# A transformer layer on eight cores: another order of the attention blocks on the first core of each pair, and two projection tiles moved from the start stage into the filling stream

### What is the reference?

```python
# x: (4, 2048, 2048) float32, 16 heads of 128, hidden size 8192
xn = layernorm(x)
q, k, v = split(xn @ w_atten.T)            # then RoPE on q and k, per head
att = softmax(where(causal, q @ k.T / sqrt(128), -inf))
s   = (att @ v) @ w_proj.T
h   = silu(xn @ w_gate) * (xn @ w_up)
h   = h where |h| is among the 2 largest of its 4 neighbours, else 0
x   = x + s * silu(h @ w_down)
```

### What does the change do?

On the first cores the block order within a head becomes 0, 1, 2, 4, 5, 6, 7, 3, 8, with PSUM banks to suit. The units k2 and q2 of group 0, head 0 (32 matmuls of 384 columns) are no longer the last two of the start stage; they are the first two of the filling stream, ahead of v3 and v4. The second cores' program is the same.

```diff
-        self.order = [0, 1, 4, 5, 6, 7, 2, 3, 8] if self.ahead else list(range(self.nb))
-        self.banks = [[0, 2, 0, 3, 0, 2, 0, 2, 0], [3, 0, 2, 0, 2, 0, 2, 0, 1]] if self.ahead else [[0] * self.nb] * 2
+        self.order = [0, 1, 2, 4, 5, 6, 7, 3, 8] if self.ahead else list(range(self.nb))
+        self.banks = [[0, 2, 0, 3, 2, 0, 2, 0, 0], [3, 0, 2, 0, 0, 2, 0, 2, 1]] if self.ahead else [[0] * self.nb] * 2
...
-            late = ["v3", "v4"]
+            late = ["k2", "q2", "v3", "v4"]
...
         self.start = []
         for i in range(self.nln):
             self.start += [("x", i)] + after.get(i, [])
-        if not p:
-            self.start += ["k2", "q2"]
```

### What did one profiled run look like?

One profiled execution on the slowest core, in us unless ns is written; L12 is line 12 of the kernel. 1 busy time (PEld: TensorE's weight loads), 2 busy tenths in 40 slices (PEclk: granted clock), 3 DMA queues, 4 the chain that ended last, 5 costly groups with the idle time before them and its releaser, 6 DMA issues.

```text
span 2220.2 us, 41255 instructions; the slowest of 8 cores (2147.8 to 2220.2 us)
## 1 busy us (share of the span) xinstructions
PE 2153.6 (97%) x14592; PEld 1357.3 (61%) x14640; DVE 854.8 (39%) x1543; ACT 658.2 (30%) x1442; POOL 136.7 (6%) x260
## 2 busy tenths in 40 slices
PE   4899999999999999999999999999999999999998
PEld 3566666776666666666666666666665666666665
DVE  5567776667610133444443333444443111110111
ACT  4455555555531222222222222222222000000000
POOL 0000000000000000000000000000000000000000
PEclk9999999999999999999999999999999999999999
DMA  9333443322356534343433445354544876655661
GB/s 251 72 61 58 78 75 60 74 57 52 71 128 145 103 62 76 58 77 59 75 67 68 70 86 97 79 98 81 96 80 90 273 155 131 132 120 114 134 131 44
DMA packets 95201, 213.13 MB, mean 96 GB/s; under 512 B 11154, under 2 KB 60306, under 8 KB 93330
## 3 DMA queue, kind: packets, MB, share of 16 engines
q0 software_dynamic: 36864, 134.23, 36.2%
q1 hardware_dynamic: 57170, 75.59, 10.6%
q10 hardware_dynamic: 960, 0.59, 0.1%
HBM read 306.84 MB, written 28.31 MB: 151 GB/s over the span
## 4 chain that ended last, share of the span: by engine, by line
PE 93%; DVE 3%; issue 2%; DMA 1%; ACT 0%; DVEq 0%; SPq 0%; ACTq 0%
PE ps L646 43%; PE ps L664 23%; PE ps L515 9%; PE ps L616 6%; PE ps L503 5%; PE ps L572 2%; PE ps L560 2%; PE ps L491 1%; PE ps L546 1%; DMA arena<-xN 1%; DVE arena L892 1%; DVE arena L861 0%; PE ps L548 0%; DVE arena L837 0%; DMA arena<-arena 0%
## 5 line engine op out<-in xcount | busy, mean ns | idle before, releaser
L646 PE MATMUL ps<-arena 128*128 128x384 bf16 x5952 | 967.4, 326 | 0.0
L646 PEld LDWEIGHTS ps<-arena 128*128 128x128 bf16 x5952 | 582.4, 98 | 384.8
L664 PE MATMUL ps<-arena 128*128 128x384 bf16 x3072 | 500.8, 327 | 2.5 <-DVE arena L970 2.5
L664 PEld LDWEIGHTS ps<-arena 128*128 128x128 bf16 x3072 | 300.9, 98 | 202.4 <-issue 4.5
L970 DVE TENSOR_TENSOR arena<-arena,ps 128x384 f32<-128x384 f32 x186 | 102.8, 553 | 659.8 <-PE ps L646 633.3
L515 PE MATMUL ps<-arena 128*128 128x384 bf16 x1536 | 281.4, 329 | 0.4 <-issue 0.3
L805 ACT ACTIVATE arena<-arena 128x384 f32<-128x384 f32 x192 | 100.5, 523 | 607.4 <-DVE arena L970 607.4
L515 PEld LDWEIGHTS ps<-arena 128*128 128x128 bf16 x1536 | 143.7, 99 | 79.1 <-issue 4.0
L977 DVE TENSOR_TENSOR arena<-arena 128x384 f32<-128x384 f32 x48 | 26.8, 559 | 426.5 <-ACT arena L820 416.0
L820 ACT ACTIVATE arena<-ps 128x384 f32<-128x384 f32 x48 | 23.6, 491 | 476.9 <-PE ps L664 471.2
L892 DVE TENSOR_REDUCE arena<-ps 128x1 f32<-128x128 f32 (+2 forms) x144 | 118.2, 821 | 94.0 <-PE ps L548 94.0
(11 more groups left out here) (51 smaller groups left out, 1168.8 us busy)
## 6 DMA issues: line engine op xcount, KB each, us to landing
arena<-wgu POOLq DMA_DIRECT2D x128, 512.0 KB, 6.2
arena<-wd POOLq DMA_DIRECT2D x64, 512.0 KB, 6.1
arena<-wqkv POOLq DMA_DIRECT2D x48, 512.0 KB, 6.4
arena<-xN SPq DMA_DIRECT2D x9, 1024.0 KB, 12.0
d_s<-arena SPq DMA_DIRECT2D x48, 192.0 KB, 2.8
d_hT<-arena SPq DMA_DIRECT2D x24, 384.0 KB, 5.9
arena<-d_hT SPq DMA_DIRECT2D x4, 2304.0 KB, 18.0
arena<-d_s SPq DMA_DIRECT2D x48, 192.0 KB, 4.9
```

The source lines that it names most:

```text
L646: mm = e.matmul(ps[2 * b + up][:, 0:P.tw], w[:, f, :], M.xn_own[:, f, t * P.tw:(t + 1) * P.tw], start=(f == 0), stop=(f == NF - 1))
L664: mm = e.matmul(ps[P.nt * (fc % P.fcs) + t][:, 0:P.tw], w[:, j, :], M.hT[16 * q + j][:, t * P.tw:(t + 1) * P.tw], start=(q == 0 and j == 0 ...
```

### How long did it take before?

| what | value |
|---|---|
| time, median of 3 runs | 2280.35 us (2223.14 to 2400.09) |
| time of the profiled execution | 2221.76 us |
| its span, slowest core (core 0) | 2220.2 us |
| spans of cores 0, 2, 4, 6 | 2220.2, 2218.5, 2219.4, 2218.6 us |
| spans of cores 1, 3, 5, 7 | 2147.9, 2149.1, 2148.4, 2147.8 us |
| TensorE busy on core 0 | 2153.6 us (97%) |
| VectorE, ScalarE busy on core 0 | 854.8 us (39%), 658.2 us (30%) |

### Faster or slower?

Change in run time: -0.64%.

| | before | this |
|---|---|---|
| median of all runs, us | 2224.62 (6 runs, 2223.14 to 2400.09) | 2209.53 (6 runs, 2209.15 to 2560.61) |
| median without disturbed runs, us | 2223.55 (4 runs) | 2209.50 (5 runs) |
| profiled execution, us | 2221.76 | 2209.55 |
| spans of cores 0, 2, 4, 6, us | 2220.2, 2218.5, 2219.4, 2218.6 | 2207.0, 2207.1, 2207.5, 2208.0 |
| spans of cores 1, 3, 5, 7, us | 2147.9, 2149.1, 2148.4, 2147.8 | 2149.5, 2158.6, 2149.2, 2158.5 |

The ratio is 0.9936, with a 95% interval of 0.9920 to 0.9951: 0.64% faster, about 14 us. (Single executions of every kernel here, the one before too, are disturbed on one half of the chip, sometimes on both, and take up to 2570 us; ratios leave them out, and so do all times given in the experiments.)

A forecast was written before the change was run, and what follows sets the result against it. The first cores, about 2219 us with TensorE 97% busy, were taken to set the end; -6.4 - 1.5 + 2.5, about -5.5 us from 2221.76, gave 2216 us, range 2204 to 2284 us.

The forecast's parts named there:

- Within 2%: Whole kernel: its time changes by no more than 2% either way, chance 0.94; faster or slower by over 2%, 0.03 each.
- The hole at the third window: Head 0, 77 to 83.5 us: TensorE's 6.37 us wait for the late first exponential goes, about 6.4 us gained.
- 1.5 us of lower clock: Behind the third window's wait: the lower granted clock costs about 1.5 us of matmul time, most of it removed.
- The 5.36 us of matmuls is only moved: k2 and q2, start stage to filling stream: their 5.36 us of matmuls move without gain or loss.
- The block order, "plus or minus 3 us": Windows of the first cores: each block's own chain is left alone, TensorE's named waits are small; plus or minus 3 us.
- What is given back: Behind the third window's maximum: k2's rope waits for its swap, delaying a later block's division; 1 to 4 us, summed as 2.5.
- The rival, 16 us lost because the long blocks fall worse against the ropes: Blocks 4 to 7 and 8: each of 16 heads waits 1 us more, giving 2232 us; no separate chance given.

### Why was the prediction right in its range and short of the gain?

I predicted 2216 us, 5.5 us of gain counted from the profiled 2221.76 us, as the first cores' matter alone; it is 2209.5 us, 14 us or 0.64% of gain (ratio 0.9936 [0.9920, 0.9951]; 12.2 us from one profiled execution to the other). "Within 2%" holds, and so does the path: the second cores end near 2150 to 2159 us and set nothing. But the range, 2204 to 2284 us, is wide, and the gain is two and a half times the forecast.

**The main cause.** Three things add up, and only the first had been seen. In the spans, as means over the four first cores, the gain is 11.8 us: 4.2 by an earlier end of the start stage, because k2 and q2 left it and came back into the filling stream almost for nothing; 5.2 in head 0, because a long wait of TensorE is gone; 2.8 in heads 1 to 15; less 0.4 behind attention.

1. *The hole at the third window: right, in cause and size.* Before, TensorE waited 6.4 us at the scores of the third window for an exponential, behind VectorE, which first rotated k2 and q2. I forecast these 6.4 us and 1.5 us of lower clock removed and 2.5 given back, 5.4 net; head 0 went from 38.6 to 33.4 us. I had named VectorE's program order and the busy DMA engines; the hole needs both. With k2 and q2 merely rotated later, and no matmul moved, head 0 takes 33.1 us; with VectorE's order kept and the weight pieces merely held back, VectorE waits 2.2 instead of 7.3 us for the swapped halves of k2 and head 0 takes 32.0 us. Either repair alone gives about 7 us (ratios 0.9969 and 0.9967), half of what the change gives.

2. *"The 5.36 us of matmuls is only moved": wrong, and the step that cost the forecast most.* Nearly all of it left the start stage: four kernels with k2 and q2 in it start their windows at 71.8 to 72.5 us and the one before at 71.2, three without at 67.0 to 67.2, 4.8 us less on average. In the stream each of 144 windows got 85 more columns, 0.036 us at the rate of 163 ns for 384 columns, or 4.9 us in heads 1 to 15. Those heads grew by only 1.2 us with the old order (500.8 to 502.0) and by 0.4 with the new one, both with the pieces free (497.6 to 498.0) and held (498.9 to 499.3). In a pair of kernels without the hole, which differ only in where the tiles stand, the stream is the better place by 4.2 us of span. I had taken "TensorE is busy 97%" to mean that the windows had no room. They had: by the starts of the matmuls, TensorE lost 27.7 us of heads 1 to 15 in the kernel before, ahead of the transposes of the softmax and of the products with the values, and the waits that the profile lists there come to only 13.6 us. With the tiles added, the time lost between matmuls fell by 3.5 us in the old order and by 4.5 in the new one, and that is what was saved. TensorE's busy time in these heads is 484.6 us against 484.1 with the new order and the tiles still in the start stage, although 4.9 us of matmuls were added.

3. *The block order, "plus or minus 3 us": the bound was right, the sign was not called.* With only the order changed, heads 1 to 15 are 3.2 us shorter; 0.56 us of it has moved behind the last cut, and 2.6 us is less time lost between matmuls, most of it ahead of the transposes (7.2 to 4.5 us). Without the hole the order shortens these heads by 1.8 us and the time by 1.0. It brings more by what it allows. With the tiles moved and the old order kept, block 6, the first to need k2 and q2, is the fifth window and TensorE waits 5.1 us there; in the new order it is the sixth and waits 2.0. Head 0 takes 38.0 us in the one and 33.4 in the other. That is why order alone gave 3 us and tiles alone 6 (2220 and 2218 us against 2224), and both 14.

4. *What is given back: the size was right, the reason was not.* I put 1 to 4 us on k2's swap landing late. The 2.0 us that TensorE now waits are for q2's rotation, and VectorE reaches it with no wait for a DMA: holding the weight pieces back left the 2.0 us as they were and the kernel at 2209.1 us. That 2.5 us had been put there was luck.

5. *The rival, 16 us lost because the long blocks fall worse against the ropes:* it did not come; heads 1 to 15 together are 2.8 us shorter than before.

What stays open: why the losses fall ahead of the transposes in the one order and ahead of the products in the other. In single windows they fall by more (0.08 and 0.15 us ahead of the products in the sixth and seventh window of a head, core 2, new order) than the 0.036 us of matmuls that a window got. So filling alone does not account for them; the units of the stream also end at other places in the windows, and the work of ScalarE behind them moves with them. That this plays a part is argued and not shown: no run parts the two. That the later heads grew by 1.2 us in one order and 0.4 in the other is not to be explained: two kernels that differ only in the held pieces differ by 1.3 us there (497.6 and 498.9).

### What carries over to other kernels?

An engine that is shown 97% busy in a stage of many short windows can still have room, and the starts of its instructions show it where the busy share does not: filling work moved from a stage that has TensorE to itself into such a stream came back at about a quarter of its length or less. When a unit is moved later, count in windows how far its consumer stands behind it, rotations and swaps on other engines included, and order the consumers so that this distance covers the chain; here one window more was worth 4.6 us in the first head. And where an in-order engine waits for a small DMA ahead of urgent work, look both at what it could do first and at which large transfer was issued just before the small one.

### What did the runs show of the hardware?

- VectorE waited 7.3 us for the two small copies in SBUF that swap the halves of k2, when one weight piece of 512 KB had been issued 0.3 us before them and another 2.3 us after, and 2.2 us when the pieces were held back.
- A busy TensorE in the profile is not a full one: with 4.9 us of matmuls more in heads 1 to 15 its busy time there rose by 0.5 us in the new order (484.1 to 484.6), and by 1.2 us with the weight pieces held back (484.1 to 485.3).
- The granted clock fell after the long waits and not after the short one: 0.64 and 0.79 in the stretches around and behind a wait of 6.4 us, 0.78 behind one of 5.1 us, and 1.00 throughout with waits of 1.9 to 2.0 us. At the lower level, 1.2 GHz, 7 matmuls of 384 columns took 2.42 us, at the higher one 8 took 1.46. The Trainium skill, "TensorE: Matmul & The Clock Gate", section "Why this matters for your kernels", warns of such drops when TensorE idles too long between bursts; this trace agrees, and it is why the wait of 5.1 us cost head 0 4.6 us (38.0 against 33.4) and not only the 3.1 us by which it is longer than the wait of 2.0: TensorE's busy time in that head was 32.8 us instead of 31.1.
